# GpSimd makes the second norm's root ahead of the shift of the kept values

## Chip, cores and metric

One core of a Trainium2 chip runs the whole program. The metric is device time in microseconds of one execution. The kernel before takes 1240.99 us in the median of three runs (1238.81 to 1243.21).

## What is computed

A two-layer model in float32 on 8 x 512 tokens of width 128. Layer 0 is a small attention over heads and a gated feed-forward part. Layer 1 is a stack of eight blocks of linear attention with post-norms, and after it a mixture of 64 experts with 8 chosen per token. The change lies in the eight blocks. Cut to what matters:

```python
for i in range(8):
    residual = x
    Q = fmap(x @ Wq[i] + bq[i]);  K = fmap(x @ Wk[i] + bk[i]);  value = x @ Wv[i] + bv[i]
    KV = einsum('nsh,nsh->nh', K, value);  Ksum = sum(K, axis=1)
    Z = 1.0 / (Q * Ksum[:, None, :] + 1e-6)
    attn_out = gelu((Q * KV[:, None, :] * Z) @ Wo[i] + bo[i])
    x = _ln(attn_out + residual, ln1_s[i], ln1_b[i])       # first norm
    residual = x
    ff_out = gelu(gelu(x @ W1[i] + b1[i]) @ W2[i] + b2[i])
    x = _ln(ff_out + residual, ln2_s[i], ln2_b[i])         # second norm
```

where `_ln` subtracts the mean and multiplies by `rsqrt(var + 1e-6)` before scale and bias.

## The kernel before

The tokens are cut into 8 chunks of 512 (one batch item each). The activations live in SBUF twice: `k.xt`, transposed (channels on the partitions), which the matmuls read, and `kept` (a view of `k.base`), token-major, which holds the residual for the first norm. Eight blocks times eight chunks are 64 items, numbered n; item n has block g and chunk c.

The blocks are a software pipeline written out by hand. One loop runs over steps s, and the same loop stands in the program of every engine. In step s an engine does the piece of work with lag l for item s - l: `item(s, lag)` gives (n, g, c) or nothing. The lags are `A_WO` 1 (output product of the attention), `A_N1` 2 (first norm), `A_W1` 3, `A_W2` 4 (feed-forward products), `A_N2` 5 (second norm), `A_RET` 6 (the normed values return). So eight items are at work in one step, each at another stage, and the order of the lines within the loop body is each engine's order of work; engines wait for one another by semaphores only. Steps -4 to 6 still carry chunks of layer 0's feed-forward part between them; from step 64 on the routing of the experts begins.

The order of the work around the change, by engine, in one step of the pipeline:

- TensorE: Q product (L728), K product (L730), transposes back of the second norm (L465, from `base`), V product (L740), second feed-forward product (L807), transposes of the second residual sum (L429), first feed-forward product (L685) around the transposes back of the first norm (L465, from `c_third`), output product (L696).
- VectorE: statistics of the first norm (L436, L441), the weights' product (L1149), two steps on the Q values (L1156, L1158), first norm applied (L456 to `c_third`), L1182, L1187, L1189 on Q and K, statistics of the second norm (L436, L441 from a bank), x1 (L1245), bias of the output product (L1132), second norm applied (L456 to `base`), the product of K and V (L1263).
- ScalarE: exponentials (L960, L963), return of the second norm (L969), logarithm and exponential (L975, L978), the GELUs (L1015, L929, L940), with two table loads.
- GpSimd: root of the first norm (L447, L449), `qz` (L1425), the second residual sum (L1447), the shift of the kept values by the second norm's bias (L1451), root of the second norm (L447, L449), the first residual sum (L1463), the kept values times the second norm's scale (L1469).

A root is `norm_rstd`: it waits for the statistics, adds eps (L447), waits for itself and raises to the power -1/2 (L449), on 128 x 4 numbers. `norm_apply` (L456) on VectorE waits for it. The shift of step s belongs to item s - 7, the root of the second norm to item s - 5; the first waits for L1469 of the step before, the second for VectorE's L441. In the first eight steps GpSimd also copies a chunk of `k.xt` (L1472).

Of the kernel before, what the change touches and what calls it, by code (L numbers as in the profile page):

```python
# [444 lines left out]
def norm_rstd(pool, k, L, n, c):  # L445
    pool.wait_ge(L.mv_done, 2 * n + 2)
    pool.tensor_tensor(L.var[:], L.mv[:, :, 1], L.eps[:], ALU.add).then_inc(L.rstd_done, 1)  # L447
    pool.wait_ge(L.rstd_done, 2 * n + 1)
    pool.tensor_tensor(L.rstd[:, c % 2, :], L.var[:], k.mhalf[:], ALU.pow).then_inc(L.rstd_done, 1)  # L449
# [27 lines left out]
def stage_bcd(nc, k, a):  # L477
# [10 lines left out]
    with ExitStack() as ctx:  # L488
# [41 lines left out]
        L2 = Norm(nc, ctx, sem, "c_ln2", b_fwd, b_back, k.eps6, kept, NC, pair(part(third, 4, 2)))  # L530
        zb_done, res_done = sem("zb_done"), sem("res_done")

        A_WO, A_N1, A_W1, A_W2, A_N2, A_RET = 1, 2, 3, 4, 5, 6
# [3 lines left out]
        def item(s, lag):  # L537
            n = s - lag
            return (n, n // NC, n % NC) if 0 <= n < N else None

        def done(eng, sem, s, lag):
            if item(s, lag):
                eng.wait_ge(sem, s - lag + 1)
# [847 lines left out]
        def _(pool):  # L1391
# [5 lines left out]
            for s in range(-HEAD, FROM + ROUTE):  # L1397
# [7 lines left out]
                if (i := item(s, A_N1)) and not mixed:  # L1405
                    n, g, c = i
# [14 lines left out]
                if i := item(s, A_WO):  # L1421
                    n, g, c = i
# [5 lines left out]
                if (i := item(s, A_N1)) and mixed:  # L1428
                    n, g, c = i
# [13 lines left out]
                if i := item(s, A_W2):  # L1443
                    n, g, c = i
                    pool.wait_ge(g2_done, n + 1)
                    done(pool, L2.fwd_done, s, A_W2 + 2)
                    pool.tensor_tensor(L2.y[:, c % 2, :], g2[:], k.xt[:, at(c)], ALU.add).then_inc(L2.y_ready, 1)  # L1447
                if (i := item(s, A_RET + 1)) and i[1] < BLOCKS - 1:
                    n, g, c = i
                    pool.wait_ge(res_done, 2 * n + 1)  # L1450
                    pool.tensor_tensor(kept[:, c, :, :], kept[:, c, :, :], column(g, 2), ALU.add).then_inc(res_done, 1)  # L1451
                if i := item(s, A_N2):
                    n, g, c = i
                    norm_rstd(pool, k, L2, n, c)
                if i := item(s, A_WO):
                    n, g, c = i
                    pool.wait_ge(g1_done, n + 1)
# [6 lines left out]
                if (i := item(s, A_RET)) and i[1] < BLOCKS - 1:  # L1464
                    n, g, c = i
# [98 lines left out]
```

## Time and profile before

| | |
|---|---|
| median of three runs | 1240.99 us |
| the profiled execution | 1241.36 us, span 1239.7 us |
| TensorE matmul busy | 1158.4 us, 93% of the span |
| VectorE busy | 978.7 us, 79% |
| GpSimd busy | 844.5 us, 68% |
| ScalarE busy | 814.3 us, 66% |
| mean granted TensorE clock | 0.96 |

The span is the time from the first to the last instruction on the core; the execution's own time lies 1.7 us above it. Busy shares are means over stages with different limits: the blocks run from about 218 to 1045 us, and from 318 to 985 us they run alone. The granted clock is given as a share of TensorE's full 2.4 GHz.

### The profile page before, as it was taken

To read this page: it belongs to the slowest core of one execution; us is meant where nothing else is said; L and a number is where in the kernel's file an instruction comes from. 1 tells how busy PE (TensorE), PEld (TensorE's weight loads), DVE (VectorE), ACT (ScalarE), POOL (GpSimd) and SP (SyncE) were. 2 spreads that over 40 slices of the span, in tenths; PEclk is the share of its full clock that TensorE was granted. 3 is DMA by queue.
4 is the path that set the end of the run, shared out by engine and by line. 5 is a ranking of instruction groups with operands and counts; after the bars stand their busy time and mean duration, and the time that the engine had idled before them with its cause. 6 is when DMAs were issued, how large, how long until landed. Compare 5 with 4: busy or idle time off the path is not lost. (4 is left out here: it accounts for less than half of the span.)

```text
span 1239.7 us, 19627 instructions
## 1 busy us (share of the span) xinstructions
PE 1158.4 (93%) x5353; PEld 719.7 (58%) x5353; DVE 978.7 (79%) x3409; ACT 814.3 (66%) x1346; POOL 844.5 (68%) x960
## 2 busy tenths in 40 slices
PE   6999979998999999999999999999999996679967
PEld 5888864444555555455555555555555554648866
DVE  6999965678788888888888888888888887856446
ACT  2444432666788878878878887887887875525335
POOL 4777761135777777777777777777777776657774
PEclk9999999999999999999999999999999998669779
DMA  2000005000000200200200200200200020436563
GB/s 96 2 1 2 2 2 199 1 1 0 1 1 1 101 1 1 101 1 1 101 1 0 101 1 0 101 1 1 103 5 1 1 85 1 75 78 205 160 192 86
DMA packets 43036, 56.12 MB, mean 45 GB/s; under 512 B 13701, under 2 KB 32615, under 8 KB 42928
## 3 DMA queue, kind: packets, MB, share of 16 engines
q1 hardware_dynamic: 35760, 43.05, 11.2%
q0 software_dynamic: 7168, 11.81, 3.3%
q8 instruction: 45, 0.74, 0.3%
q14 instruction: 63, 0.52, 0.1%
HBM read 40.94 MB, written 24.66 MB: 53 GB/s over the span
## 5 line engine op out<-in xcount | busy, mean ns | idle before, releaser
L685 PE MATMUL bank<-xt,wf 128*128 128x512 f32 x512 | 251.8, 594 | 2.3 <-DVE c_fourth L1125 1.2
L807 PE MATMUL bank<-c_second,wf 128*128 128x512 f32 x512 | 230.2, 592 | 1.4 <-DVE c_fifth L1199 1.4
L929 ACT ACTIVATE c_second<-bank,wf 128x512 f32<-128x512 f32 x256 | 167.8, 681 | 54.6 <-PE bank L685 54.2
L807 PEld LDWEIGHTS bank<-c_second,wf 128*128 128x128 f32 x512 | 96.7, 190 | 121.3 <-issue 121.3
L449 POOL TENSOR_TENSOR c_ln_rstd<-c_ln_var,mhalf 128x4 f32<-128x4 f32 x128 | 135.7, 1060 | 10.0
L1425 POOL TENSOR_TENSOR c_first<-c_first 128x512 f32<-128x512 f32 x64 | 81.4, 1272 | 66.0 <-ACT c_first L978 64.8
L456 DVE TENSOR_SCALAR base<-bank,c_ln_mv,c_ln_rstd 128x128 f32<-128x128 f32 x256 | 87.4, 404 | 45.0 <-POOL c_ln_rstd L449 41.6
L456 DVE TENSOR_SCALAR c_third<-c_third,c_ln_mv,c_ln_rstd 128x128 f32<-128x128 f32 x256 | 99.6, 451 | 29.1 <-POOL c_ln_rstd L449 26.6
L1447 POOL TENSOR_TENSOR c_third<-c_third,xt 128x512 f32<-128x512 f32 x64 | 84.0, 1312 | 55.1 <-ACT c_third L1015 55.0
L1463 POOL TENSOR_TENSOR c_third<-c_third,base 128x512 f32<-128x512 f32 x64 | 81.2, 1269 | 36.1 <-ACT c_third L940 36.0
L685 PEld LDWEIGHTS bank<-xt,wf 128*128 128x128 f32 x512 | 82.5, 191 | 37.2 <-issue 32.4
L940 ACT ACTIVATE c_third<-c_third 128x512 f32<-128x512 f32 x64 | 40.3, 629 | 75.2 <-DVE c_third L1132 75.0
L696 PEld LDWEIGHTS bank<-c_wo_kv,c_first 128*128 128x128 f32 x512 | 67.2, 191 | 30.6 <-issue 30.6
L955 ACT ACT_TABLE_LOAD x65 | 83.4, 1283 | 1.2
L993 ACT ACT_TABLE_LOAD x65 | 83.4, 1283 | 1.2
L1469 POOL TENSOR_TENSOR base<-base,c_third 128x512 f32<-128x512 f32 x56 | 71.3, 1273 | 0.0
L1451 POOL TENSOR_TENSOR base<-base,c_third 128x512 f32<-128x512 f32 x56 | 71.0, 1268 | 0.0
L216 PE MATMUL bank<-ident,a_prod 128*128 128x128 f32 x512 | 63.7, 279 | 7.0 <-issue 4.2
L447 POOL TENSOR_TENSOR c_ln_var<-c_ln_mv,eps 128x4 f32<-128x4 f32 x128 | 35.3, 276 | 50.2 <-DVE c_ln_mv L441 50.2
L740 PE MATMUL bank<-xt,wqkv 128*128 128x512 f32 x128 | 68.8, 619 | 0.1
L696 PE MATMUL bank<-c_wo_kv,c_first 128*128 128x128 f32 x512 | 67.5, 275 | 0.0
L730 PE MATMUL bank<-xt,wqkv 128*128 128x512 f32 x128 | 65.4, 592 | 0.0
(228 smaller groups left out, 2785.6 us busy)
## 6 DMA issues: line engine op xcount, KB each, us to landing
contrib<-zeros SPq DMA_DIRECT2D x32, 512.0 KB, 5.5
c_first<-in_wgu SPq DMA_DIRECT2D x32, 192.0 KB, 2.4
c_first<-in_wd SPq DMA_DIRECT2D x32, 96.0 KB, 3.2
wf<-in_w SPq DMA_DIRECT2D x8, 258.0 KB, 2.9
wf<-in_w SPq DMA_DIRECT2D x8, 256.5 KB, 3.0
xt<-in_xt SPq DMA_DIRECT2D x8, 256.0 KB, 5.0
rows<-base SPq DMA_DIRECT2D x8, 256.0 KB, 5.3
out<-c_third SPq DMA_DIRECT2D x32, 64.0 KB, 2.2
```

The lines of the kernel that those rows point to most:

```text
L449: pool.tensor_tensor(L.rstd[:, c % 2, :], L.var[:], k.mhalf[:], ALU.pow).then_inc(L.rstd_done, 1)
L456: ts = dve.tensor_scalar(L.xn[:, c % L.ring, j, :], L.tile(c, j), L.mv[:, j, 0:1], L.rstd[:, c % 2, j:j + 1], ALU.subtract, ALU.mult)
L685: pe.matmul(b_h[j % 2][:], k.wf1[:, g % 2, j * P:(j + 1) * P], k.xt[:, at(c)], start=True, stop=True).then_inc(hp_done, 1)
L696: mm = pe.matmul(b_g[:, j * D:(j + 1) * D], qz[:, c % 2, j * TILE:(j + 1) * TILE], wo_kv[:, c % 2, :], start=True, stop=True)
L807: mm = pe.matmul(b_g[:], k.wf2[:, g % 2, j * D:(j + 1) * D], h[:, c % 2, j, :], start=j == 0, stop=j == NF - 1)
L929: act.activation(h[:, c % 2, j, :], b_h[j % 2][:], ACT.Gelu_apprx_tanh, bias=k.wf1[:, g % 2, FF + j:FF + j + 1]).then_inc(hg_done, 1)
L955: act.preload_act_table_set(EXP_LN_SET)
L993: act.preload_act_table_set(GELU_SET)
L1425: pool.tensor_tensor(qz[:, c % 2, :], qf[:, c % 2, :], z[:], ALU.mult).then_inc(qz_done, 1)
L1447: pool.tensor_tensor(L2.y[:, c % 2, :], g2[:], k.xt[:, at(c)], ALU.add).then_inc(L2.y_ready, 1)
L1463: pool.tensor_tensor(chunks(L1.y[:, c % 2, :]), chunks(g1), kept[:, c, :, :], ALU.add).then_inc(L1.y_ready, 1)
L1469: pool.tensor_tensor(kept[:, c, :, :], kept[:, c, :, :], column(g, 1), ALU.mult).then_inc(res_done, 1)
```

## The change

In GpSimd's loop body the three lines that make the root of the second norm move up by one place: they stood behind the shift of the kept values (L1451) and stand now ahead of it, directly behind the second residual's sum (L1447). Waits, operands and counts are the same.

```diff
@@ -1445,13 +1445,13 @@
                     pool.wait_ge(g2_done, n + 1)
                     done(pool, L2.fwd_done, s, A_W2 + 2)
                     pool.tensor_tensor(L2.y[:, c % 2, :], g2[:], k.xt[:, at(c)], ALU.add).then_inc(L2.y_ready, 1)
+                if i := item(s, A_N2):
+                    n, g, c = i
+                    norm_rstd(pool, k, L2, n, c)
                 if (i := item(s, A_RET + 1)) and i[1] < BLOCKS - 1:
                     n, g, c = i
                     pool.wait_ge(res_done, 2 * n + 1)
                     pool.tensor_tensor(kept[:, c, :, :], kept[:, c, :, :], column(g, 2), ALU.add).then_inc(res_done, 1)
-                if i := item(s, A_N2):
-                    n, g, c = i
-                    norm_rstd(pool, k, L2, n, c)
                 if i := item(s, A_WO):
                     n, g, c = i
                     pool.wait_ge(g1_done, n + 1)
```

## Rows read from the trace of the kernel before

**Rows 1.** Busy time by stretch: start:end, length, each engine's busy us, granted clock, DMA share, GB/s.
```profile
318.10:984.80 666.70, 663.75 (x2353) 348.41 (x2352) 565.91 (x2077) 538.27 (x728) 502.16 (x506) 1.00 0.08 29
1045.00:1239.70 194.70, 152.28 (x1099) 133.76 (x1097) 116.05 (x546) 88.31 (x255) 127.05 (x136) 0.78 0.47 127
```
**Rows 2.** Timeline of TensorE: start, duration, engine, line, operation, tiles, count [idle before, releaser].
```profile
318.18 1.02 PE L728 MATMUL bank<-xt,wqkv 128*128 128x512 f32 x2
...
722.66 1.02 PE L728 MATMUL bank<-xt,wqkv 128*128 128x512 f32 x2
...
724.38 0.60 PE L465 MATMUL bank<-ident,base 128*128 128x128 f32 x4
...
734.33 1.02 PE L728 MATMUL bank<-xt,wqkv 128*128 128x512 f32 x2
...
736.33 0.63 PE L465 MATMUL bank<-ident,base 128*128 128x128 f32 x4
...
746.51 1.02 PE L728 MATMUL bank<-xt,wqkv 128*128 128x512 f32 x2
...
984.85 1.02 PE L728 MATMUL bank<-xt,wqkv 128*128 128x512 f32 x2
```
**Rows 3.** Waits: engine and line, what it waited for, total us, instances, longest.
```profile
DVE base L456 <- POOL c_ln_rstd L449: 41.6, 32, 2.4
```
**Rows 4.** Timeline of VectorE in a short step and the long one behind it.
```profile
726.37 0.43 DVE L1156 TENSOR_SCALAR c_first<-c_first 128x512 f32<-128x512 f32 x1 [0.27 <-ACT c_first L960]
...
727.34 1.12 DVE L456 TENSOR_SCALAR c_third<-c_third,c_ln_mv,c_ln_rstd 128x128 f32<-128x128 f32 x4
...
732.81 0.69 DVE L1132 TENSOR_TENSOR c_third<-bank,c_third 128x512 f32<-128x512 f32 x1 [0.72 <-PE bank L696]
734.82 1.37 DVE L456 TENSOR_SCALAR base<-bank,c_ln_mv,c_ln_rstd 128x128 f32<-128x128 f32 x4 [1.32 <-POOL c_ln_rstd L449]
```
**Rows 5.** Timeline of GpSimd in the same two steps.
```profile
726.29 1.02 POOL L449 TENSOR_TENSOR c_ln_rstd<-c_ln_var,mhalf 128x4 f32<-128x4 f32 x1
...
731.03 1.27 POOL L1447 TENSOR_TENSOR c_third<-c_third,xt 128x512 f32<-128x512 f32 x1 [0.73 <-ACT c_third L1015]
732.25 1.27 POOL L1451 TENSOR_TENSOR base<-base,c_third 128x512 f32<-128x512 f32 x1
...
733.76 1.02 POOL L449 TENSOR_TENSOR c_ln_rstd<-c_ln_var,mhalf 128x4 f32<-128x4 f32 x1
734.75 1.27 POOL L1463 TENSOR_TENSOR c_third<-c_third,base 128x512 f32<-128x512 f32 x1
```
**Rows 6.** Timeline of VectorE in steps 7 and 8, the first that have both pieces.
```profile
326.26 0.37 DVE L441 BATCH_NORM_AGGREGATE c_ln_mv<-c_ln_st 128x2 f32<-128x6 f32 x4
...
328.32 0.69 DVE L1132 TENSOR_TENSOR c_third<-bank,c_third 128x512 f32<-128x512 f32 x1 [0.94 <-PE bank L696]
...
331.60 0.86 DVE L436 BATCH_NORM_STATS2 c_ln_st<-c_third 128x6 f32<-128x128 f32 x4
...
332.57 0.37 DVE L441 BATCH_NORM_AGGREGATE c_ln_mv<-c_ln_st 128x2 f32<-128x6 f32 x4
...
334.89 2.07 DVE L456 TENSOR_SCALAR c_third<-c_third,c_ln_mv,c_ln_rstd 128x128 f32<-128x128 f32 x4 [0.91 <-POOL c_ln_rstd L449]
...
338.54 0.88 DVE L436 BATCH_NORM_STATS2 c_ln_st<-bank 128x6 f32<-128x128 f32 x4
```
**Rows 7.** Timeline of GpSimd in steps 7 and 8.
```profile
325.86 1.27 POOL L1447 TENSOR_TENSOR c_third<-c_third,xt 128x512 f32<-128x512 f32 x1 [0.73 <-ACT c_third L1015]
...
329.75 1.27 POOL L1463 TENSOR_TENSOR c_third<-c_third,base 128x512 f32<-128x512 f32 x1
...
332.19 0.61 POOL L1472 COPY xt<-xt 128x512 f32<-128x512 f32 x1
...
335.51 1.36 POOL L1425 TENSOR_TENSOR c_first<-c_first 128x512 f32<-128x512 f32 x1 [0.66 <-ACT c_first L978]
```
**Rows 8.** GpSimd's L449 from 318 to 985 us: duration ns min/median/max.
```profile
L449 POOL TENSOR_TENSOR c_ln_rstd<-c_ln_var,mhalf x112: 1017/1018/1289, 321.4 to 983.8; 128x4 f32<-128x4 f32 x112
```

## The prediction, made before the change was run

> **What bounds the kernel now.** I read the table of busy time first. In the stretch in which the eight blocks run alone, from 318 to 985 us, TensorE is busy for 663.75 of 666.70 us at a granted clock of 1.00 (its upper level, 2.4 GHz), VectorE for 565.91, GpSimd for 502.16 [rows 1]. That looks like a full TensorE, with nothing to win. So I went to TensorE's timeline and took the start of one instruction that runs once a step, the Q product (L728), as the step's clock. The first step of this stretch starts at 318.18, the 57th at 984.85 [rows 2]: 56 steps in 666.67 us, a mean of 11.90. They aren't equal. From 722.66 to 734.33 is 11.67, from 734.33 to 746.51 is 12.18 [rows 2]. Taking the differences of all 57 starts gives 28 steps of 11.65 to 11.68, 1 of 11.73 and 27 of 12.03 to 12.18; from the fourth on they alternate. The instructions are the same in both kinds, so the short step is what TensorE needs for them and the long one holds a wait of 0.51. The busy share hides it, because a matmul that is held back is also drawn close behind the one before it.
>
> Where is it? In the short step the transposes back of the second norm (L465 from `base`) start 1.72 after L728 (724.38), in the long one 2.00 (736.33) [rows 2]; the rest is lost on them and on L740 right behind. They wait for VectorE's L456 on `base`, which ran from 734.82 to 736.19 after an idle time of 1.32 that GpSimd's L449 ended [rows 4]. That wait recurs: 41.6 us in 32 instances over the kernel [rows 3]. And L449 (733.76 to 734.78) stands behind L1451 (732.25 to 733.52), the shift of the kept values, which nobody waits for at that moment [rows 5].
>
> **The change part by part.** No instruction is added or removed; the additions at L447 and roots at L449 of the second norm change places with L1451 in the 56 steps that have L1451 (the steps numbered 7 to 62). Earlier and later steps have one of the two only and stay as they are. GpSimd issues no transfer in these stages, so no queue is passed.
>
> *The root comes earlier.* In the long step L1447 starts at 731.03 and the next instruction at 732.25. L447 then starts there and not behind L1451. It takes 0.29 (L449 starts 1.51 after L1451, which takes 1.22 of them), so L449 runs from 732.54 to 733.56 with the 1.02 of its row [rows 5]. VectorE's L1132 ends at 733.50 [rows 4], so L456 starts at about 733.6 in place of 734.82: 1.2 earlier, and the need of TensorE (1.72 after 734.33, that is 736.05) is met 1.1 early. The 0.51 goes.
>
> *The shift comes later, and L1463 is behind it.* Where the statistics (L441) are ready when L1447 ends, the three instructions only permute: 0.29 + 1.02 + 1.22 ends at the same time as before, and L1463 (734.75) starts where it did [rows 5]. Cost nothing. Where they are not ready, GpSimd now waits, with the shift and L1463, the first norm's residual sum, behind it; before, the shift filled that wait. This happens after the long step's backlog: L436 on the second norm started at 338.54 [rows 6], the statistics end 1.35 later (339.89), L447 and L449 at 341.2, L1451 at 342.4. L1463 could start at 341.2 in the old order, where the shift filled the wait, and at 342.4 in the new one: up to 1.2 late, once.
>
> *Does the backlog remain?* It comes from elsewhere. L456 on the first norm (four pieces) takes 1.12 when it is alone [rows 4] and 2.07 when GpSimd's L1425 starts within it [rows 6, 7]: 334.89 against 335.51. These 0.95 put off L436 on the second norm, L1132, ScalarE's L940 and with it the next step's order. L456 was late because L436 on the first norm was (331.60), that because VectorE's L456 on `base` was. So the question is whether that collision ends too. I walk the first changed steps. L1447 at 325.86; statistics ready at 326.63 (L441, 326.26 + 0.37) [rows 6, 7], before L1447 ends. L447 at 327.09, L449 at 327.37 to 328.39, L1451 to 329.63, L1463 at 329.75 as before [rows 7]. VectorE: L1132 ends at 329.01, L456 on `base` 329.09 to 330.45 (1.37), L1263 0.7 more; L436 waits for L1463, 329.75 + 1.27 = 331.02, and starts at 331.06, not 331.60 [rows 6]. Its statistics end 1.34 later (332.57 + 0.37 against 331.60 [rows 6]), at 332.40. GpSimd is at the copy L1472 (332.19) until 332.80 [rows 7], which exists in the first eight steps only. L447 and L449 then end at 334.11 (0.29 + 1.02), L456 on the first norm runs 334.1 to 335.2, and L1425 comes at 335.51 [rows 7]: no collision, by 0.3. In later steps L1472 is gone. Relative to L728: L1463 ends at 1.18, L436 ends its statistics at 2.56, L449 at 3.9, L456 at 5.1, and L1425 comes at 5.67 (335.51 minus 329.84, the step's start being 318.18 + 11.66): a margin of 0.5. L436 on the second norm is then ready to go at 7.09, as soon as TensorE's transposes are, and its statistics end 0.5 before L1447 does. This order repeats itself with all of VectorE, ScalarE and GpSimd waiting for TensorE. If one step does collide, L1425 of the next is late as well, since L1132 and with it L940 and ScalarE's whole order were late, so the collision need not repeat.
>
> What is late next: TensorE itself, at 11.66.
>
> *The sum.* 666.67 minus 56 x 11.66 = 666.67 - 652.96 = **13.7 us**. The new overlaps are bounded by rows. L449 beside VectorE's work on the Q values took 1.02 (726.29, with L1156 from 726.37 at 0.43) [rows 4, 5], and the longest of the 112 L449 in the stretch is 1.29 [rows 8]: between 0 and 0.27 each, less than the margins of 0.3 and 0.5, so nothing on the path; I take 0. L1451 beside L1132 and L456 on `base`: the trace has L1463, of the same size and kind, beside that L456 (734.75 beside 734.82), which took 1.37, no more than elsewhere: I take 0. At the end of the stretch the gain is handed on whole, as the routing behind it is a chain from the last step; a phase of half a step at its start may give or take up to 1 us, and in the last 195 us, where the granted clock was 0.78 in the mean [rows 1], so between the two levels of 1.2 and 2.4 GHz, the same change in step can cost or give back something at each waiting place; I put 2 us either way on it, an estimate. The profiled execution took 1241.36 (span 1239.7), so 1227.7 (span 1226.0); it stands 0.37 above the median 1240.99, so the forecast is **1227.3**.
>
> **The rivals.** *Nothing gained (1241).* TensorE is already full, or another wait takes the 0.51: the next candidate is L740, which needs L1263. For it: the busy time, with 2.95 us idle in 666.70. Against it: the two lengths of step, and L1263 stands directly behind L456 on `base`, so it moves with it. Of the busy time, the Trainium skill (Perfetto Trace Analysis, Identifying the Most-Contended Engine) says that matmul busy share is a poor measure for TensorE and the weight loads a better one; those are 348.41 of 666.70 [rows 1], 52%, so by the page there is room, and the trace agrees by its two lengths of step.
>
> *Half (1234).* The wait of L465 goes but the collision stays in every other step, in the order L436, L447, L449, L1451, L1463, L436, L449, L456 (2.07), L1182 to L1189, each behind the other: 1.35 + 0.29 + 1.02 + 1.22 + 1.27 + 1.34 + 0.29 + 1.02 + 2.07 + 1.58 (from the end of L456 at 336.96 to L436 at 338.54 [rows 6]) = 11.45, with 0.2 to 0.3 for five hand-overs 11.7, and 12.2 if both L449 take their longest [rows 8]. At 11.9 in every other step's place, half of 13.7 is left.
>
> *Slower (1255).* The same ring closes in every step. Mechanism: VectorE's L456 on the first norm meets L1425 each time, L436 on the second norm is late each time, GpSimd waits for it with the shift and L1463 queued, and the next first norm is late again. It decides at 4.55 after L728: if L456 starts later, it isn't done when L1425 comes at 5.67. Then all 56 steps take 12.17, 56 x 0.51 = 28.6 in place of 13.7: +14.9 less a little, 1255. One cause would be that L449 and VectorE's L1156 and L1158 exclude each other: two times 0.43 [rows 4] later, L456 would start at 4.8. Rows speak against it (726.29 beside 726.37, neither lengthened). The Trainium skill (SBUF — State Buffer, Who interferes with whom) states this rule: a VectorE `tensor_scalar` within SBUF and a GpSimd instruction share one port pair, and the second blocks fully until the first ends. The trace agrees for L456 against L1425 (0.95 lost) but not for the small L449.
>
> *It doesn't do what it says:* the condition on the two items is met in all of steps 7 to 62; I give this no chance of its own.
>
> **How the numbers follow.** Full gain 0.75 (1224.5 to 1230.5), half 0.06, nothing 0.10, slower 0.09. 0.3% is 3.7 us, about what can be told from no change. Faster by more than that: 0.81; within it 0.10; slower 0.09. The range holds the first two cases and the bounds of the unknown costs: 1224.5 to 1236.
>
> **What would show it.** All L728 starts 11.65 to 11.68 apart from 318 on; L465 on `base` 1.72 behind L728 in every step; the wait of VectorE's L456 on `base` for L449 gone or a few tenths; L456 on the first norm 1.12 in every step, 0.5 ahead of L1425; L1451 between L449 and L1463, the latter no later than 11.6 after L728; ends of the blocks at about 971 in place of 984.85. Wrong would be: steps that still alternate (half or nothing), or L447 on the second norm waiting for L441 in most steps with L456 at over 2 (slower).

## The result

The changed kernel takes 1225.58 us in the median (1223.39 to 1226.78), the kernel before, run beside it, 1241.07. The ratio is 0.9871, its 95% interval 0.9856 to 0.9887: 1.3% faster, some 15.5 us where 13.7 were forecast. The span of the profiled execution fell from 1239.7 to 1223.7.

| from the profiles | before | after |
|---|---|---|
| step 7 starts (L728) | 318.18 | 317.22 |
| from there to step 63, 56 steps | 666.67 | 652.54 |
| from there to the end | 254.80 | 253.98 |
| steps of more than 11.8 us among the 56 | 27 | 0 |

TensorE's timeline of the changed kernel, three starts of L728 and the transposes back of the second norm behind them; the rows answer to [rows 2]:

```profile
725.05 1.02 PE L728 MATMUL bank<-xt,wqkv 128*128 128x512 f32 x2
...
726.77 0.60 PE L465 MATMUL bank<-ident,base 128*128 128x128 f32 x4
...
736.71 1.02 PE L728 MATMUL bank<-xt,wqkv 128*128 128x512 f32 x2
...
738.42 0.60 PE L465 MATMUL bank<-ident,base 128*128 128x128 f32 x4
...
748.36 1.02 PE L728 MATMUL bank<-xt,wqkv 128*128 128x512 f32 x2
```

Every step is now 11.65 or 11.66 long, and L465 starts 1.71 or 1.72 behind L728 in each. The busy time by stretch shows the same in sums: TensorE without a gap in 652.60 us at the full clock, VectorE 14 us less at work than in [rows 1]. L456 on the first norm alone is 28 us less, since the time in which it was blocked counted as busy (28 of its 56 instances took 2.06 to 2.21 in the stretch of before, none takes more than 1.12 now); the records of instructions that now follow a wait are some 14 us longer in sum. The first row is the changed stretch, the second the last 194 us, where the mean clock was 0.77.

```profile
317.20:969.80 652.60, 652.60 (x2354) 349.86 (x2353) 551.68 (x2080) 541.88 (x729) 488.17 (x507) 1.00 0.08 30
...
1030.00:1223.70 193.70, 152.26 (x1099) 133.72 (x1097) 116.02 (x545) 88.18 (x255) 127.39 (x136) 0.77 0.44 127
```

The wait for the root, 41.6 us in 32 instances in [rows 3], is down to this row, all four instances behind the stretch, from 990 us on:

```profile
DVE base L456 <- POOL c_ln_rstd L449: 5.9, 4, 2.4
```

One step of GpSimd (the shift is L1454 here) and the rows of VectorE that belong to it; they answer to [rows 5] and [rows 4]:

```profile
727.98 1.03 POOL L449 TENSOR_TENSOR c_ln_rstd<-c_ln_var,mhalf 128x4 f32<-128x4 f32 x1
730.73 1.28 POOL L1425 TENSOR_TENSOR c_first<-c_first 128x512 f32<-128x512 f32 x1 [1.73 <-ACT c_first L978]
732.73 1.27 POOL L1447 TENSOR_TENSOR c_third<-c_third,xt 128x512 f32<-128x512 f32 x1 [0.72 <-ACT c_third L1015]
733.96 0.20 POOL L447 TENSOR_TENSOR c_ln_var<-c_ln_mv,eps 128x4 f32<-128x4 f32 x1
734.24 1.02 POOL L449 TENSOR_TENSOR c_ln_rstd<-c_ln_var,mhalf 128x4 f32<-128x4 f32 x1
735.23 1.27 POOL L1454 TENSOR_TENSOR base<-base,c_third 128x512 f32<-128x512 f32 x1
736.62 1.28 POOL L1463 TENSOR_TENSOR c_third<-c_third,base 128x512 f32<-128x512 f32 x1
```

```profile
729.04 1.12 DVE L456 TENSOR_SCALAR c_third<-c_third,c_ln_mv,c_ln_rstd 128x128 f32<-128x128 f32 x4
...
732.14 0.89 DVE L436 BATCH_NORM_STATS2 c_ln_st<-bank 128x6 f32<-128x128 f32 x4 [0.32 <-PE bank L429]
...
735.19 0.69 DVE L1132 TENSOR_TENSOR c_third<-bank,c_third 128x512 f32<-128x512 f32 x1 [0.87 <-PE bank L696]
735.80 1.36 DVE L456 TENSOR_SCALAR base<-bank,c_ln_mv,c_ln_rstd 128x128 f32<-128x128 f32 x4
```

The root ends at 735.26, before L1132 does (735.88), so L456 on `base` follows L1132 with no wait. L456 on the first norm ends at 730.16, 0.57 ahead of L1425 (730.73), and takes its undisturbed 1.12. The waits that VectorE has left in these rows, 0.32 and 0.87, are for TensorE; one more in each step, 0.29 ahead of L1156, is for ScalarE.

### The profile page after: what moved, and what is told of

Same layout as the page of the kernel before. It is cut to its first block and busy times, and to the rows that moved or that the text cites. A ratio compares the mean times of both kernels' runs of the same rounds, so it can differ in the third digit from the quotient of the medians.

```text
span 1223.7 us, 19627 instructions
## 1 busy us (share of the span) xinstructions
PE 1145.7 (94%) x5353; PEld 719.2 (59%) x5353; DVE 963.8 (79%) x3409; ACT 817.2 (67%) x1346; POOL 830.8 (68%) x960
## 3 DMA queue, kind: packets, MB, share of 16 engines
q1 hardware_dynamic: 35760, 43.05, 10.9%
## 5 line engine op out<-in xcount | busy, mean ns | idle before, releaser
L807 PE MATMUL bank<-c_second,wf 128*128 128x512 f32 x512 | 230.3, 592 | 1.4 <-DVE c_fifth L1199 1.4
L807 PEld LDWEIGHTS bank<-c_second,wf 128*128 128x128 f32 x512 | 96.8, 190 | 121.2 <-issue 121.2
L1425 POOL TENSOR_TENSOR c_first<-c_first 128x512 f32<-128x512 f32 x64 | 81.4, 1272 | 112.3 <-ACT c_first L978 112.3
L449 POOL TENSOR_TENSOR c_ln_rstd<-c_ln_var,mhalf 128x4 f32<-128x4 f32 x128 | 130.8, 1022 | 10.0
L1447 POOL TENSOR_TENSOR c_third<-c_third,xt 128x512 f32<-128x512 f32 x64 | 82.4, 1288 | 48.4 <-ACT c_third L1015 48.4
L1463 POOL TENSOR_TENSOR c_third<-c_third,base 128x512 f32<-128x512 f32 x64 | 81.3, 1271 | 24.9 <-ACT c_third L940 18.2
L456 DVE TENSOR_SCALAR base<-bank,c_ln_mv,c_ln_rstd 128x128 f32<-128x128 f32 x256 | 87.0, 402 | 5.9 <-POOL c_ln_rstd L449 5.9
L1132 DVE TENSOR_TENSOR c_third<-bank,c_third 128x512 f32<-128x512 f32 x64 | 44.2, 691 | 56.2 <-PE bank L696 56.1
L436 DVE BATCH_NORM_STATS2 c_ln_st<-bank 128x6 f32<-128x128 f32 x256 | 57.0, 285 | 24.4 <-PE bank L429 24.3
L456 DVE TENSOR_SCALAR c_third<-c_third,c_ln_mv,c_ln_rstd 128x128 f32<-128x128 f32 x256 | 71.5, 343 | 5.6 <-POOL c_ln_rstd L449 1.1
L1454 POOL TENSOR_TENSOR base<-base,c_third 128x512 f32<-128x512 f32 x56 | 71.3, 1273 | 0.0
L1469 POOL TENSOR_TENSOR base<-base,c_third 128x512 f32<-128x512 f32 x56 | 71.2, 1271 | 0.0
L740 PE MATMUL bank<-xt,wqkv 128*128 128x512 f32 x128 | 65.7, 595 | 0.1
## 6 DMA issues: line engine op xcount, KB each, us to landing
xt<-in_xt SPq DMA_DIRECT2D x8, 256.0 KB, 5.4
rows<-base SPq DMA_DIRECT2D x8, 256.0 KB, 4.5
```

Of the source, the lines that this page charges most:

```text
L456: ts = dve.tensor_scalar(L.xn[:, c % L.ring, j, :], L.tile(c, j), L.mv[:, j, 0:1], L.rstd[:, c % 2, j:j + 1], ALU.subtract, ALU.mult)
L807: mm = pe.matmul(b_g[:], k.wf2[:, g % 2, j * D:(j + 1) * D], h[:, c % 2, j, :], start=j == 0, stop=j == NF - 1)
L1425: pool.tensor_tensor(qz[:, c % 2, :], qf[:, c % 2, :], z[:], ALU.mult).then_inc(qz_done, 1)
L1463: pool.tensor_tensor(chunks(L1.y[:, c % 2, :]), chunks(g1), kept[:, c, :, :], ALU.add).then_inc(L1.y_ready, 1)
```

## The experiments

Two questions were open: whether the late root by itself costs the time, or only through the meeting of VectorE's L456 and GpSimd's L1425; and whether the slower case of the forecast exists. All runs were compared with the kernel before on the same chip (1241.4 to 1242.3 us). This table has what decides, from each profile: the length of the stretch of 56 steps (56 x 11.652 is 652.5), the end of the second norm's root and the start of L456 on the first norm, both relative to L728 in the steady steps, and that L456's duration, in us.

| kernel | stretch | 2nd root (L449) ends | 1st norm's L456 starts, takes | median us |
|---|---|---|---|---|
| before, short / long step | 666.67 | 12.1 / 12.1 | 4.68, 1.12 / 5.65, 2.14 | 1241 |
| after | 652.54 | 10.20 | 3.99, 1.12 | 1225.6 |
| e1 shift on 2 columns | 652.54 | 10.37 | 3.99, 1.12 | 1227.6 |
| e2 shift on 64 columns | 652.54 | 10.89 | 3.99, 1.12 | 1228.0 |
| e3 shift on 96 columns | 652.54 | 11.17 | 4.36, 1.12 | 1228.2 |
| e4 L1425 on a quarter | 652.54 | 11.43 | 4.98, 1.12 | 1227.6 |
| e5 shift ahead of L1447 | 652.54 | 10.67 | 3.99, 1.12 | 1229.0 |
| e6 shift behind L1463 | 679.20 | 12.35 | 5.96, 2.07 | 1257.0 |
| e7 after, 1 extra on VectorE | 652.54 | 10.21 | 4.15, 1.11 | 1226.4 |
| e11 after, 2 extra | 652.54 | 10.21 | 4.47, 1.11 | 1227.0 |
| e8 after, 3 extra | 687.26 | 12.46 to 12.59 | 6.09, 2.06 to 2.18 | 1262.7 |
| e9 / e10 change in odd / even steps | 655.33 / 655.53 | - | 4.4 to 5.5, 1.12 or 2.1 | 1230.5 / 1231.9 |
| e12 e6 with L1425 on a quarter | 652.54 | 10.42 | 4.99, 1.12 | 1230.0 |

**The shift made shorter (e1 to e3).** In the order of before:

```diff
-pool.tensor_tensor(kept[:, c, :, :], kept[:, c, :, :], column(g, 2), ALU.add).then_inc(res_done, 1)
+pool.tensor_tensor(kept[:, c, :, 0:w], kept[:, c, :, 0:w], column(g, 2)[:, :, 0:w], ALU.add).then_inc(res_done, 1)
```

with w = 2, 64 and 96.

> The kernel before, in its own order, with the shift (L1451) made on 2 of 128 columns only; the other 126 columns of the kept values go without the second norm's bias, so its time is that of a kernel with almost no shift. Theory (the root is late by the shift's 1.22 us, and from that the two-step cycle follows): L1451 takes 0.2 us, the root ends at 10.4 after L728, VectorE's second L456 starts at 10.9, all steps from 318 us on take 11.65, 1225.5 us. Rival (another part of the order, such as L1463 or TensorE itself, sets the time): 1241 us.

> The kernel before with the shift on 64 of 128 columns (the other half of the bias is left out). Theory: the loss has a threshold, it needs a root so late that the first norm's L456 is still at work when L1425 comes. L1451 takes 0.65, the root ends at 10.8, L1132 at 10.83, so nothing is late: 1225.5 us. Rival (the loss is in proportion to the shift's length): half of 15.5 is left, 1233 us.

> The kernel before with the shift on 96 of 128 columns (a quarter of the bias is left out). Theory (threshold at 4.55 after L728 for the start of the first norm's L456): L1451 takes 0.96, the root ends at 11.1, L436 on the first norm starts 0.3 late, L456 on the first norm at 4.3 to 4.4 and ends ahead of L1425 at 5.67: 1225.5 us, all steps 11.65. Rival (proportional): 1237 us.

Ratios 0.9891 (0.9875 to 0.9908), 0.9888 (0.9871 to 0.9904) and 0.9894 (0.9877 to 0.9911). The loss isn't in proportion to the shift. Taking off a quarter of it, 0.26 us of GpSimd's time in a step, gives back all of it. In e3 VectorE's L456 on `base` did wait 0.3 for the root and L436 on the first norm came later, but L456 on the first norm, from 4.36 on, was done before L1425. So there is a threshold. With three quarters of the shift L456 on the first norm starts at 4.36; with all of it, in step 8 of the kernel before, it starts at 5.05, and it meets L1425.

**L1425 made shorter (e4).** Again in the order of before, with the full shift:

```diff
+pool.memset(part(first, 8, 2), 0.5).then_inc(qz_set, 1)
+pool.wait_ge(qz_set, 1)
...
-pool.tensor_tensor(qz[:, c % 2, :], qf[:, c % 2, :], z[:], ALU.mult).then_inc(qz_done, 1)
+pool.tensor_tensor(qz[:, c % 2, 0:64], qf[:, c % 2, 0:64], z[:, 0:64], ALU.mult).then_inc(qz_done, 1)
```

> The kernel before, in its own order and with its full shift, but L1425 multiplies a quarter of its columns only (the other three quarters keep a constant set once at the start, so the attention's output is wrong there). L1425 falls from 1.27 to about 0.4. Theory (the late root alone doesn't hold up TensorE; the meeting of VectorE's L456 with L1425 is a needed link): L456 loses 0.3 at most in place of 0.95, second L436 at about 8 after L728, the root at 11.4, L456 on base ends at 12.9 ahead of TensorE's need at 13.38: steps of 11.65, 1226 us. Rival (the late root alone costs the 0.51): 1241 us.

Ratio 0.9886 (0.9869 to 0.9902). The rows of GpSimd and VectorE (L1428 is L1425, L1454 the shift) show a late root without a loss:

```profile
720.61 0.34 POOL L1428 TENSOR_TENSOR c_first<-c_first 128x64 f32<-128x64 f32 x1 [0.73 <-ACT c_first L979]
722.61 1.27 POOL L1450 TENSOR_TENSOR c_third<-c_third,xt 128x512 f32<-128x512 f32 x1 [1.67 <-ACT c_third L1016]
723.84 1.27 POOL L1454 TENSOR_TENSOR base<-base,c_third 128x512 f32<-128x512 f32 x1
725.07 0.20 POOL L447 TENSOR_TENSOR c_ln_var<-c_ln_mv,eps 128x4 f32<-128x4 f32 x1
725.35 1.02 POOL L449 TENSOR_TENSOR c_ln_rstd<-c_ln_var,mhalf 128x4 f32<-128x4 f32 x1
```

```profile
719.91 1.12 DVE L456 TENSOR_SCALAR c_third<-c_third,c_ln_mv,c_ln_rstd 128x128 f32<-128x128 f32 x4 [0.91 <-POOL c_ln_rstd L449]
...
726.40 1.37 DVE L456 TENSOR_SCALAR base<-bank,c_ln_mv,c_ln_rstd 128x128 f32<-128x128 f32 x4 [0.64 <-POOL c_ln_rstd L449]
```

VectorE waits 0.64 for the root behind the shift in every step, and every step is 11.65 all the same. L456 on the first norm starts as late as in step 8 of before (4.98; there 5.05), but is 1.12 long. The shorter L1425 also frees 0.93 of GpSimd's order. That isn't what helps: behind L1425 GpSimd waited for ScalarE's L1015 in the kernel before too, 0.73 in the short step [rows 5] and 1.00 in the long one. So at this lateness, a root that ends at 11.43 with L456 on `base` ending at 12.83, the late root costs nothing without the meeting: it is the first link, not the price. This settles the first question.

Why does the late root, which puts VectorE's L1149 off by 0.55 (3.03 for 2.48 after L728), make L456 on the first norm a whole 1.0 late (4.98 for 3.99)? The other half is lost on the first norm's root itself. These are rows of the kernel before, in the long step:

```profile
738.20 0.42 DVE L1156 TENSOR_SCALAR c_first<-c_first 128x512 f32<-128x512 f32 x1
738.65 0.43 DVE L1158 TENSOR_SCALAR c_first<-c_first 128x512 f32<-128x512 f32 x1
739.99 2.13 DVE L456 TENSOR_SCALAR c_third<-c_third,c_ln_mv,c_ln_rstd 128x128 f32<-128x128 f32 x4 [0.91 <-POOL c_ln_rstd L449]
```

```profile
738.19 0.49 POOL L447 TENSOR_TENSOR c_ln_var<-c_ln_mv,eps 128x4 f32<-128x4 f32 x1 [0.92 <-DVE c_ln_mv L441]
738.75 1.20 POOL L449 TENSOR_TENSOR c_ln_rstd<-c_ln_var,mhalf 128x4 f32<-128x4 f32 x1
```

When the statistics are this late, VectorE's L1156 follows L1149 without a gap and starts together with L447, which then takes 0.49 in place of 0.20, and L449 takes 1.20 in place of 1.02. In the stretch of before this is so in 28 of 56 first roots, in e4 in 54, in the changed kernel in none.

**The shift elsewhere (e5, e6).** The shift's four lines stand ahead of L1447 in e5, behind L1463 in e6.

> The kernel before with the shift moved the other way, ahead of L1447 (behind L1425), so that the root stands directly behind L1447 as in the changed kernel but L1447 itself comes 0.5 later, since GpSimd had only 0.7 us idle there. Theory: L1447 at 8.1 after L728, root ends at 10.7, ahead of L1132's end at 10.8: all steps 11.65, the time of the changed kernel within 0.3%. Rival (the gain needs the early L1447 as well): steps of 11.9 and more, 1235 us and up.

e5: ratio 0.9891 (0.9873 to 0.9908), the stretch as in the changed kernel to the hundredth. It is a second way to the same gain: GpSimd's idle 0.7 ahead of L1447 takes up part of the shift, and the 0.46 by which L1447 is late is hidden.

> The changed kernel with the shift put off further, behind L1463. Root and L1463 are as early as can be, but L1469 and the first norm's root come behind the shift: L449 on the first norm ends at 5.0 after L728 and not 3.9, so VectorE's L456 meets L1425. Theory (the meeting alone doesn't hold up TensorE as long as the second root is early): steps stay at 11.65 to 11.7, the time of the changed kernel within 0.3%. Rival (the meeting is what costs): 0.5 or more in each or in every other step, 1240 us and up.

This expectation was wrong. e6 is slower than the kernel before, 1256.97 us, ratio 1.0104 (1.0078 to 1.0130). Its steps are 12.10 to 12.20 from step 9 on, not in twos. Step 7 is 11.65; step 8 is 13.11, and L456 on the first norm takes 3.10 in it, as it meets both L1425 and L1447. GpSimd and VectorE (the shift is L1463 here, the first residual sum L1459):

```profile
708.67 1.27 POOL L1459 TENSOR_TENSOR c_third<-c_third,base 128x512 f32<-128x512 f32 x1 [0.66 <-ACT c_third L940]
709.90 1.27 POOL L1463 TENSOR_TENSOR base<-base,c_third 128x512 f32<-128x512 f32 x1
711.12 1.27 POOL L1469 TENSOR_TENSOR base<-base,c_third 128x512 f32<-128x512 f32 x1
...
714.43 1.29 POOL L1425 TENSOR_TENSOR c_first<-c_first 128x512 f32<-128x512 f32 x1 [0.73 <-ACT c_first L978]
```

```profile
711.25 1.23 DVE L1149 TENSOR_SCALAR c_wo_kv<-wo,c_kvsum 128x128 f32<-128x128 f32 x1
...
713.74 2.07 DVE L456 TENSOR_SCALAR c_third<-c_third,c_ln_mv,c_ln_rstd 128x128 f32<-128x128 f32 x4 [0.44 <-POOL c_ln_rstd L449]
```

Two meetings, not one. L1149 takes 0.25 to 0.29 in most steps of the kernels before and after; here it starts 0.13 behind L1469 and ends with it, 1.23 long. With 0.97 lost there and 0.95 at L456, VectorE is at work for 640.58 of 679.30 us and waits only 0.44 in a step. The expectation for e6 had the first norm's root late, and with it one meeting, and had missed L1149. And the busy share is no help again:

```profile
319.40:998.70 679.30, 677.84 (x2354) 342.39 (x2353) 640.58 (x2077) 535.56 (x727) 489.81 (x505) 1.00 0.08 28
```

TensorE counts as 99.8% busy in the slower of the two orders, more than the 99.6% of [rows 1]. Its weight loads do tell them apart, 342.39 of 679.30 against 349.86 of 652.60.

**One of the two meetings taken out (e12).** The order of e6, and L1425 on a quarter as in e4.

> The order with the shift behind L1463 (12.11 us a step), with L1425 on a quarter of its columns (three quarters keep a constant, so the attention's output is wrong there). It takes the meeting of L456 and L1425 out and leaves the other one that this order showed, L1149 beside L1463 and the shift (1.23 in place of 0.26). Theory (VectorE's order is full there with both meetings, and has room with one): steps of 11.65, 1227 us. Rival (the late first root in GpSimd's order is enough): 12.1 a step, 1257 us.

Ratio 0.9902 (0.9886 to 0.9919). L1149 (L1150 here) still meets GpSimd and takes 1.26:

```profile
717.42 1.26 DVE L1150 TENSOR_SCALAR c_wo_kv<-wo,c_kvsum 128x128 f32<-128x128 f32 x1
```

and yet all steps are 11.65. With the meeting at L456 gone, the one at L1149 is hidden. So e6's loss needs the meeting with L1425; whether that one alone would be enough in this order wasn't tried.

**VectorE put off in the changed kernel (e7, e11, e8).** One, two or three of these lines ahead of the first norm's L456, in steps 7 to 63; each takes 0.32 of VectorE's order.

```diff
+if 7 <= s < N:
+    dve.tensor_scalar(pad_t[:, 0, :], k.zeros[:, 0:480], 1.0, None, ALU.mult)
```

> The changed kernel with one extra VectorE instruction of about 0.4 us on scratch data ahead of the first norm's L456, in steps 7 to 63. It stays within the margin of 0.57 to L1425: L456 starts at 4.4, steps 11.65, time of the changed kernel within 0.3%. A theory without margin (VectorE's chain is the bound in the changed kernel): 56 x 0.4 = 22 us more.

> The changed kernel with two extra VectorE instructions ahead of the first norm's L456. Each takes 0.32 in the order, so L456 starts at 4.5 after L728, just below the 4.55 named in the forecast as the point from which it decides: no meeting, steps of 11.65, the time of the changed kernel within 0.3%. A lower threshold would give steps of 11.9 and more, 1240 us and up.

> The changed kernel with three such instructions (1.2 us), so that L456 can't be done before L1425 comes. It forces the ring of the forecast's slower case: second L436 late, L447 waiting for L441 with the shift and L1463 queued. Theory: the ring of 11.7 plus 0.8 for the part of the extra work that nothing hides, 12.3 to 12.6 a step, 1262 to 1278 us. Rival (VectorE has slack, busy 551 of 652 us, and takes 1.2 more in each step without loss): 1226 us.

e7 ratio 0.9867 (0.9850 to 0.9884), e11 0.9880 (0.9864 to 0.9897), e8 1.0154 (1.0135 to 1.0174). The first 0.64 are free to the hundredth of a microsecond in the stretch, the next 0.32 cost 34.7 us. In e8 step 7 still has L456 at 4.79 and 1.11 long; step 8 has it at 4.80 and 2.23 long; from step 10 on every step takes 12.23 to 12.35. The ring of the forecast can be read off (the shift is L1459, the first residual sum L1468):

```profile
719.82 1.27 POOL L1452 TENSOR_TENSOR c_third<-c_third,xt 128x512 f32<-128x512 f32 x1 [0.74 <-ACT c_third L1016]
722.44 0.20 POOL L447 TENSOR_TENSOR c_ln_var<-c_ln_mv,eps 128x4 f32<-128x4 f32 x1 [1.35 <-DVE c_ln_mv L441]
722.72 1.02 POOL L449 TENSOR_TENSOR c_ln_rstd<-c_ln_var,mhalf 128x4 f32<-128x4 f32 x1
723.71 1.27 POOL L1459 TENSOR_TENSOR base<-base,c_third 128x512 f32<-128x512 f32 x1
```

```profile
713.90 0.87 DVE L436 BATCH_NORM_STATS2 c_ln_st<-c_third 128x6 f32<-128x128 f32 x4 [0.44 <-POOL c_third L1468]
...
717.25 2.18 DVE L456 TENSOR_SCALAR c_third<-c_third,c_ln_mv,c_ln_rstd 128x128 f32<-128x128 f32 x4
```

GpSimd waits 1.35 for the second statistics with the shift and the first residual sum queued, and VectorE in turn waits 0.44 for that sum. So the slower case exists in the new order; what keeps the changed kernel out of it is worth more than 0.64 and less than 0.96 us of extra work in a step.

The expectation added 0.8 a step for extra work that nothing hides. Its time came out at the lower edge of its range, but not for that reason, since in the ring the extra lines stand beside the first norm's root:

```profile
715.89 1.32 POOL L449 TENSOR_TENSOR c_ln_rstd<-c_ln_var,mhalf 128x4 f32<-128x4 f32 x1
```

```profile
716.77 0.40 DVE L1178 TENSOR_SCALAR c_pad_t<-zeros 128x480 f32<-128x480 f32 x1
```

The last of them ends at 717.17, the root at 717.21, and L456 starts at 717.25. By these rows they lengthen the ring at most by what they add to L449, 1.32 against the 1.20 of the long steps before. So an estimate for the ring without them is 12.1 to 12.35. Whether it would hold itself up once the extra work stops wasn't run, as the work is there in every step from 7 to 63.

Steps 7 and 8 of e8 show the point at which it tips (L1430 is L1425):

```profile
323.94 1.11 DVE L456 TENSOR_SCALAR c_third<-c_third,c_ln_mv,c_ln_rstd 128x128 f32<-128x128 f32 x4
...
335.61 2.23 DVE L456 TENSOR_SCALAR c_third<-c_third,c_ln_mv,c_ln_rstd 128x128 f32<-128x128 f32 x4
```

```profile
324.83 1.68 POOL L1430 TENSOR_TENSOR c_first<-c_first 128x512 f32<-128x512 f32 x1 [1.09 <-ACT c_first L979]
...
336.49 1.27 POOL L1430 TENSOR_TENSOR c_first<-c_first 128x512 f32<-128x512 f32 x1 [1.07 <-ACT c_first L979]
```

In step 7 the last of L456's four pieces starts 0.13 ahead of L1430 by the records, goes through in 0.34, and L1430 is the one held, 1.68 in place of 1.27. In step 8 it starts 0.11 ahead and is held itself, 1.46.

**The change in every other step (e9, e10).**

```diff
-if i := item(s, A_N2):
+if (i := item(s, A_N2)) and s % 2 == 1:
```

ahead of the shift, and the same with `!= 1` behind it; e10 with 0 for 1.

> The kernel before with the change made in odd steps only (s % 2 == 1). Theory (a cycle of two steps, in which the old order of one step starts the meeting of L456 and L1425 in the next): an old-order step with nothing late puts the second L456 at 11.5 after L728, the next step has the meeting, and L1463 is then late in it; at least part of the loss comes back every two steps: 1230 to 1245 us, and the same as with the even steps changed. Rival (each changed step gives its own share): half of 15.5, 1233 us for either.

> The same with the even steps changed (s % 2 == 0). Theory of a cycle that finds its own parity: the same time as with the odd steps changed, within 0.3%. Rival (the parity counts, since in the kernel before the late root stands in the odd steps, with statistics ready 1.0 ahead of L451's end, and in the even ones the statistics are late): the odd version near the changed kernel's 1226, the even one near 1241 us.

Ratios 0.9910 (0.9893 to 0.9927) and 0.9925 (0.9909 to 0.9942). Half the change gives 11.3 and 11.1 of the 14.1 us of the stretch. Both have 9 steps of 11.95 to 12.02, one in six, and otherwise 11.65 to 11.67. Which parity has the new order makes no difference. A share for each step would leave a stretch of 659.6; the two have 655.33 and 655.53 (by the time alone e10 wouldn't exclude it, as its interval holds 0.9936). The parity of before isn't it either. The range of 1230 to 1245 held, at its edge: more had been expected to come back.

What the runs show is a cycle of six steps. L456 on the first norm starts at 4.36, 4.98, 5.45, 4.97, 4.89 and 4.79, and meets L1425 in the second, third and fifth of them; the fourth is the one of 11.96. So e9 and e10 have 27 and 28 meetings in the stretch, as many as the kernel before (28), and 9 long steps where that had 27. A meeting by itself isn't the price either. What TensorE loses goes with the end of VectorE's L456 on `base`. Where a step of 11.65 has it at 12.85 or earlier, the next step is 11.65 or 11.67; at 13.28 to 13.37 the next is 11.95 to 12.02; and at the 13.51 of the kernel before it is 12.17.

## Why the prediction was right

**What bounds the kernel.** Right: the short step is TensorE's need, and the long one held a wait. e1 to e5, e7, e11 and e12 end at the same 652.54 with eight different schedules of GpSimd and VectorE around it.

**The sum.** The stretch gave 14.13 where 13.7 was forecast. The term was 56 x 11.66; the true step is 652.54 / 56 = 11.652, and 56 times the rounding is the 0.4. The rest of the span's 15.9 (16.0 from the rounded spans) lies outside: 0.96 ahead of step 7, where the two kernels are the same, and 0.82 behind step 63. Over the profiles of all kernels step 7 starts between 317.2 and 319.5 us, and the remainder is between 253.9 and 256.9 in all but e12 (258.1; the cause of that one is open, since e4, with the same change to the values, has 256.0). So these 1.8 us are within what one execution differs from another, and happened to lie on one side. The medians say the same: e1 to e5, e7 and e11, with the same stretch to the hundredth, gained 13.2 to 15.9 us on the kernel before. The 2 us for the last stages and the up to 1 us for the phase covered that; no gain or loss of the change itself in them can be told.

**The walk.** The root was forecast to end 1.2 earlier, with L1447 left at 731.03. (The prediction puts that row in the long step. It is 8.37 behind the L728 of the short one, at 722.66; what is late at its end holds up the step behind it.) It ends 1.9 earlier relative to L728 (10.20 against 12.1), as L1447 itself is now early in every step, at 7.68. The second L456 starts at 10.74 (forecast about 10.9; it follows L1132 without the 0.08 that I had added). L1463 starts at 11.57, as in step 7 of before (12.1 and 12.8 in its later steps). In step 8 the first norm's L456 starts at 4.38 where the walk had 4.3, since L449 took 1.14 beside VectorE's L1156; later at 3.99 (forecast 3.9 to 4.0) with the margin of 0.57 to L1425 (forecast 0.5). That GpSimd would not wait for the second statistics holds: they end 0.5 before L1447 does. The backlog of before was read in part only. The prediction puts the late L456 down to the late L436 and takes 0.29 and 1.02 for the first norm's root; in step 8 of before the two took 1.83 and not 1.31 (L447 0.55, L449 1.20, beside L1156 and L1158). In the steady steps of the changed kernel they take 1.31, so the sum doesn't suffer.

**TensorE's need** was put too late, at 1.72 behind L728, from the transposes (L465). In e9 L456 on `base` ends 1.64 behind the next L728, and that step still takes 11.96: L465 is only 0.06 late, and the rest is lost on L740, which waits for L1263 behind that L456, and on L807 behind it. Over the steps of before, e9 and e10, an L456 on `base` that ends up to 1.35 behind the next L728 costs at most 0.03, 1.41 costs 0.08, and from 1.63 on it costs 0.3 and more. The changed kernel's ends at 0.45 (12.10), so the gain came whole.

**The point from which it decides** was put too low: 4.55, from the whole of L456 having to end before L1425 comes. Starts at 4.62 and 4.65 (e11, steps 7 and 8) and 4.79 (e8, step 7) went by without a meeting, 4.80 in e8's step 8 met. L456 is four instructions, and only the last has to be under way, by about 0.12. The limit is near 4.8 with L1425 at 5.68, and the changed kernel starts it 0.8 before that (3.99).

**The rivals.** Nothing gained and half gained did not come. The price of the slower one, 12.17 a step and 1255 us, is near what e6 shows, 12.11 and 1257.0, though there with a second meeting at L1149 that the forecast didn't have, so that the nearness is partly luck. In e8, without that one, the ring takes 12.23 to 12.35 with three extra instructions; the 11.7 to 12.2 for it without extra work weren't measured by themselves. The condition named for it, that L449 and VectorE's L1156 and L1158 exclude each other, is met in one direction and in part: VectorE's two take 0.41 to 0.47 beside it, so they aren't held, but L449 takes 1.02 to 1.14 in the changed kernel, 1.20 in the long steps before, and 1.32 to 1.40 in e8.

**That a meeting need not repeat** was half right. In e9 and e10 the delay is worked off and comes back, three meetings and one long step in six steps. In e6 and e8 it is never worked off. What decides is, as far as the rows show, whether VectorE has time left in the step after the 0.95 is lost: in e6 it waits for nothing but 0.44. That wasn't tried by itself.

## What to carry to other kernels

In a software pipeline that is held by one engine, compare the lengths of its steps before its busy share: steps that alternate while the work doesn't are a stall in disguise, and the short one tells what there is to win. Move a long instruction that nobody waits for out from ahead of a short one that somebody does, and then look at what both are beside in time, since where two engines block each other a delay of a quarter of a microsecond can decide over half a microsecond in every second step. Counting the places where they block each other isn't enough: 28 of them cost 14 us of the stretch in the kernel before and 3 in e10. Such a gain is a threshold, so measure the margin to it (extra work put in until the time jumps) before adding anything to the faster kernel.

## What the hardware showed that was not expected

A VectorE `tensor_scalar` within SBUF that starts after a GpSimd `tensor_tensor` of 128 x 512 ends with it: L1149 of e6, 1.23 in place of 0.26, and L456, 2.06 to 2.23 in place of 1.12 where it meets L1425 alone. Only one of L456's four pieces is held, 1.28 to 1.46 in place of 0.34. By the starts in the records, over all kernels with a full L1425, every piece that starts 0.05 or less ahead of L1425, or within it, is held, every one that starts 0.12 or more ahead goes through, and in between both occur. Where the piece goes through, L1425 is longer instead, up to 1.68. This agrees with what the Trainium skill (SBUF — State Buffer, Who interferes with whom) states of the port pair that the two share. Against L449, the power of 128 x 4 numbers, the same kind of VectorE instruction runs almost undisturbed: L449 takes 1.02 in most steps and 1.40 at the longest, L1156 0.41 to 0.47. In the other direction something is held: the add ahead of it, L447, takes 0.49 in place of 0.20 when L1156 starts with it, and L449 1.20. In e4 L1425 on 128 x 64, 0.34 long, comes within L456 in every steady step, and L456 stays at 1.12. So a GpSimd instruction may hold no port for most of its time when it has few elements; that is a reading of three instructions, and no run tried the length at which it begins. L456 on `base`, which reads a bank, takes 1.36 or 1.37 beside the shift, the residual sum or nothing.
